# Linear attention in a decoder: score products per 64-token chunk, two chunks of a tile on two column groups of TensorE

## The edit

From the second head on (`after` is 0 for scores of the first head alone) each tile's product is cut in two: keys and queries of one chunk each, 64 columns of weights and 64 of moving data. The first chunk's result goes to partitions 0 to 63 and columns 0 to 63 of the tile, the second's to partitions and columns 64 to 127. The blocks off the diagonal are no longer written; they keep what the first head left, and the mask turns it to zero. The order of the work, the waits and all other engines' instructions are as before.

```diff
@@ -1966,9 +1966,11 @@
                         pe.wait_ge(masked, 2 * g + n - 1)
                     else:
                         pe.wait_ge((kvt_ok, kvn_ok)[n], 2 - n)
+                    wide = CHUNK if after else P
                     for t in range(4 * n, 4 * n + 4):
-                        ins = mm(SC[n][:, t % 4, :], qkT[:, 1, t * P:t * P + P], qkT[:, 0, t * P:t * P + P],
-                                 start=True, stop=True)
+                        for c in range(0, P, wide):
+                            cols = slice(t * P + c, t * P + c + wide)
+                            ins = mm(SC[n][c:c + wide, t % 4, c:c + wide], qkT[:, 1, cols], qkT[:, 0, cols], start=True, stop=True)
                     ins.then_inc(sc_mm, 1)
```

## What the kernel has to compute

```python
qc, kc, gvc = (to_chunks(qn), to_chunks(kn), to_chunks(gv))      # chunks of c = 64 tokens
attn = jnp.einsum('bnhid,bnhjd->bnhij', qc, kc)
dist = jnp.clip(pos[None, :] - pos[:, None], 0.0, None)
decay = jnp.exp(-0.1 * dist)
causal = pos[None, :] <= pos[:, None]
mask = jnp.where(causal, decay, 0.0)
out = jnp.einsum('bnhij,bnhjd->bnhid', attn * mask, gvc)
out = out.transpose(0, 1, 3, 2, 4).reshape(B, L, nh * d)
gate = jax.nn.silu(hs @ og_w.T)
out = out * gate
return out @ o_w.T + o_b
```

## The kernel as it stood

| what | before |
|---|---|
| time, median of 3 | 918.42 us (918.01 to 919.23) |
| profiled execution, its time and its span | 918.67 us, 916.9 us |
| TensorE matmul busy | 877.0 us (96%), 5636 instructions |
| TensorE weight load busy | 742.6 us (81%) |
| VectorE, ScalarE, GpSimd busy | 605.3, 480.2, 356.1 us |
| granted TensorE clock, mean | 0.995 of full |

### Profiler output for the unedited kernel

The page is one execution under the profiler, slowest core; times in us unless marked ns, Lnnn a source line. Parts: engine busy times, 40 slices in busy tenths (PEclk is TensorE's granted clock), DMA queues, the critical chain, the costliest instruction groups (busy, mean ns, idle before and its releaser), DMA issues.

```text
span 916.9 us, 16767 instructions
## 1 busy us (share of the span) xinstructions
PE 877.0 (96%) x5636; PEld 742.6 (81%) x5636; DVE 605.3 (66%) x1622; ACT 480.2 (52%) x1568; POOL 356.1 (39%) x304
## 2 busy tenths in 40 slices
PE   4999999999999999999899999899999999999997
PEld 4889999999999888787666666577777767789997
DVE  6577677776775375543467777666677653478887
ACT  3655665656653012243787783466666574443332
POOL 2233333343331010002465585667776663711000
PEclk9999999999999999999999999999999999999999
DMA  4112111120134100610000000000100110000000
GB/s 135 33 32 65 31 43 51 31 63 31 33 138 145 70 1 25 274 35 1 1 1 2 1 2 1 1 0 2 67 27 5 43 47 1 1 1 13 12 11 12
DMA packets 12278, 34.12 MB, mean 37 GB/s; under 512 B 2680, under 2 KB 7800, under 8 KB 11200
## 3 DMA queue, kind: packets, MB, share of 16 engines
q1 hardware_dynamic: 12224, 33.42, 10.7%
HBM read 32.36 MB, written 1.05 MB: 36 GB/s over the span
## 4 chain that ended last, share of the span: by engine, by line
PE 79%; DVE 9%; ACT 6%; issue 3%; POOL 3%; DMA 0%; SPq 0%; DVEq 0%; POOLq 0%
PE bank L1934 14%; PE bank L2356 6%; PE bank L2464 6%; PE bank L2044 5%; PE bank L1946 4%; PE bank L2392 4%; PE bank L2424 3%; PE bank L1982 3%; PE bank L2546 3%; PE bank L1970 3%; PE bank L2416 3%; PE bank L1957 3%; PE bank L2405 3%; ACT work L1723 2%; PE bank L2448 2%
## 5 line engine op out<-in xcount | busy, mean ns | idle before, releaser
L711 POOL TENSOR_TENSOR norm<-norm,half 128x8 f32<-128x8 f32 x32 | 52.6, 1644 | 142.3 <-DVE norm L931 142.3
L1934 PE MATMUL bank<-W_hi,H_hi 128*128 128x384 f32 x256 | 94.0, 367 | 0.7 <-DVE H_lo L915 0.7
L807 POOL TENSOR_TENSOR work<-work,l_rc 128x512 f32<-128x512 f32 x64 | 65.4, 1045 | 68.3 <-DVE l_rc L1288 68.3
L1934 PE MATMUL bank<-W_lo,H_hi 128*128 128x384 f32 x256 | 86.9, 340 | 0.0
L1934 PE MATMUL bank<-W_hi,H_lo 128*128 128x384 f32 x256 | 86.7, 339 | 0.0
L1769 ACT ACTIVATE work<-bank,l_nm 128x256 f32<-128x256 f32 x128 | 59.0, 473 | 49.6 <-DVE l_nm L1282 49.2
L763 POOL TENSOR_TENSOR work<-work,a_rc 128x512 f32<-128x512 f32 x64 | 65.3, 1042 | 40.7 <-DVE a_rc L1221 40.5
L1282 DVE TENSOR_REDUCE l_nm<-bank 128x2 f32<-128x512 f32 x64 | 41.2, 686 | 39.7 <-PE bank L2405 39.7
L1519 ACT COPY work<-bank 128x512 f32<-128x512 f32 x64 | 37.7, 589 | 55.2 <-PE bank L1957 55.2
L688 POOL TENSOR_TENSOR ln_r<-ln_var,half 128x2 f32<-128x2 f32 x24 | 16.8, 699 | 127.7 <-DVE ln_var L882 127.5
L1723 ACT ACTIVATE work<-bank,a_nm 128x256 f32<-128x256 f32 x128 | 60.4, 506 | 6.9 <-DVE a_nm L1217 6.6
(11 more groups left out here) (276 smaller groups left out, 2627.1 us busy)
## 6 DMA issues: line engine op xcount, KB each, us to landing
HN<-in_w_head SPq DMA_DIRECT2D x14, 512.0 KB, 3.3
work<-in_qkv_b SPq DMA_DIRECT2D x16, 192.0 KB, 3.9
o_w<-in_o_w SPq DMA_DIRECT2D x1, 2048.0 KB, 10.5
big<-in_wq SPq DMA_DIRECT2D x1, 2048.0 KB, 11.6
o_w<-in_wo_T SPq DMA_DIRECT2D x1, 2048.0 KB, 16.6
big<-in_e_gu SPq DMA_DIRECT2D x1, 2048.0 KB, 7.4
work<-in_wkc SPq DMA_DIRECT2D x1, 1536.0 KB, 7.6
big<-in_qr_T SPq DMA_DIRECT2D x1, 1536.0 KB, 6.3
```

Source lines behind the costliest of these rows:

```text
L711: nc.gpsimd.tensor_tensor(norm[:, 1, a, :], norm[:, 0, a, :], half[:, 0:NT], ALU.pow).then_inc(ss_pow, 1)
L807: nc.gpsimd.tensor_tensor(l_p[:, n], l_p[:, n], l_rc[:, n, :].unsqueeze(2).broadcast_to([P, TB, S]), ALU.mult).then_inc(lp_ok, 1)
L1934: ins = mm(PJ[t % 3][:, 0:3 * D0], x_part[:, k, cols], w_part[:, j, k, 0:3 * D0], start=(k == 0 and m == 0), stop=(k == KT - 1 and m == 2))
```

## A guess before measuring

TensorE was taken to bound the head loop; 16 x 0.053 + 0.32 + some 0.06 makes 1.23 us a head instead of 1.70, and fifteen heads save 7.1 us, giving 911.3 us, range 908.0 to 915.5.

## Measured

Change in run time: -0.87%.

| what | before | after |
|---|---|---|
| time, median | 918.67 us (918.01 to 919.23) | 910.09 us (908.73 to 913.59) |
| ratio to before, over all runs | | 0.9913, 95% interval 0.9893 to 0.9933 |
| profiled execution, time and span | 918.67, 916.9 us | 910.26, 908.4 us |
| matmul records, busy | 5636, 877.0 us | 5876, 868.7 us |
| weight load records, busy | 5636, 742.6 us | 5876, 729.6 us |

The medians differ by 8.6 us; by the interval of the ratio the changed kernel is faster by 6.2 to 9.8 us.

A forecast was written before the change was run, and what follows sets the result against it.

The forecast's parts named there:

- The bound: Head loop: TensorE is busy 98.78 of 99 us, so score time gained or lost moves the end nearly one for one.
- no new wait: Value products: VectorE's masks keep their size and come over a microsecond earlier, so no wait takes the gain back.
- The main cause: A head's scores: 32 passes of 64 columns gain only if two column groups run side by side; singly 1.70 us, nothing saved.
- The sum: One head's scores: 16 x 0.053 + 0.32 + some 0.06 gives 1.23 us, 0.47 less than 1.70.
- streaming: A head's scores: 16 pairs of 64-column passes at 0.053 us each.
- going into and out of grouping: Around and inside a head's scores: what grouping adds, together about 0.32 us, read at another grouped block.
- gaps: Between the short pairs of a head's scores: some 0.06 us.
- The step into the block: Ahead of a head's scores: 0.21 us instead of 0.12, as read ahead of another grouped block.
- The term that was too large is the step behind it: After a head's scores: 0.66 instead of about 0.60 us, as read from the transposes after another grouped block.
- 0.17: Inside the block: read from another grouped block that takes 1.87 us where its 8 pairs stream 1.70.
- the forecast 7.1: Whole kernel: fifteen heads, the first keeping full tiles, save 15 x 0.47 = 7.1 us.
- The rival: A head's scores: short 64-column loads do not overlap, 2.18 us a head, 925.6 us in all; chance of slower 0.07.

## Afterwards

### Why the prediction was right

It said 911.3 us (908.0 to 915.5); the measured times are 910.09 us and, in a second comparison, 913.23 us, against 918.67 and 918.10 us before.

**The bound.** The prediction took TensorE as the bound of the head loop, with no slack on the way to the end. That held: it is busy 95.78 of 96 us after, and the rest of the program, from the last score matmul on, takes 620.8 us after and 620.6 before. It also held that no new wait would take the gain back: none of the value products waited.

**The main cause.** Two products on different column groups (halves of TensorE's columns, one writing partitions 0 to 63 and the other 64 to 127) run side by side, loads as well as matmuls. After, a head's scores are 32 passes of 64 columns that begin in pairs, a pair every 0.06 us, and the block takes 1.08 us instead of 1.70. With both chunks of a tile sent to one column group, all else equal, the passes went singly, also 0.06 us apart, the block took 2.01 us and the kernel 927.09 us, slower than before. With the second chunk's products left out altogether the block still took 1.07 us and the kernel 909.24 us. So cutting the tile in two brings nothing by itself (32 x 64 columns are as many as 16 x 128, and on one group they took longer); the second group carries its half for free. The Trainium skill, page "TensorEngine Tiling (Array Packing)", section "Tiling Modes", says of tiles that "Different tiles can execute LdWeights and Matmul in parallel"; by that rule the trace agrees, two loads and two matmuls start by 192.62 us. The Trainium skill, page "TensorE: Matmul & The Clock Gate", section "The mechanism", says instead that loads overlap matmuls under way only where the row group differs. Here all passes use all 128 rows and the loads still overlap, so the measurement decides against that sentence as it stands. It did so before the change too, without column groups: in 99 us of the head loop loads were busy for 94.19 us and matmuls for 98.78.

**The sum.** Predicted for a head was 0.85 us of streaming, 0.32 for going into and out of grouping and 0.06 for gaps, 1.23 us in place of 1.70. Measured in the same terms it is 1.08 us for the block and 0.09 + 0.02 us around it, 1.19, and a saving of 0.51 instead of 0.47 us. The step into the block was read rightly from another place that uses groups (0.09 us more there and here). The term that was too large is the step behind it, 0.02 us instead of 0.06. Inside the block two misses cancel, which is luck: a pair costs 0.059 us (eight pairs more made the block 0.47 us longer), so 16 take 0.94 us where 0.85 + 0.06 was put, and 0.14 us are left where 0.17 was. Fifteen heads give 7.7 us; from the first head's scores to the end the profiled runs differ by 868.8 - 861.1 = 7.7 us. With eight of the fifteen heads cut it was 4.3 us, and with eight more pairs a head the kernel took 917.45 us against 918.72 beside it, ratio 0.9998 over all runs. The Trainium skill, page "TensorEngine Tiling (Array Packing)", section "Tiling Modes", says that changing the mode drains TensorE; that fits the longer steps, 0.09 us in and 0.02 us out, but no run here separates a drain from a load that comes late.

**What the range had to hold beyond the sum.** Two things that the prediction did not name move single runs by more than its error. First, the start of the program: the first head's scores, the same in all kernels, began between 46.5 and 48.9 us in the profiled runs; 0.8 us of the 8.5 us between the two spans is that. Second, the clock behind the heads: some time after an idle 1.30 us TensorE is granted 1.2 instead of 2.4 GHz, for about 3.4 us in the profiled run of the kernel before and in one of the changed kernel, and for 10.2 us in another of the changed kernel, whose span is 3.2 us longer. The five runs of the changed kernel with a mean clock of 0.994 or 0.995 took 909.8 us in the mean, the five with 0.991 took 913.3 us; none of the 31 runs of the kernel before whose clock is on record has a mean below 0.993. At 0.994 and 0.995 alone the kernel before took 918.1 us in the mean of ten runs, so 8.3 us separate the two. Taken as they came, the ten runs of the changed kernel took 911.6 us in the mean and the thirteen of the kernel before beside them 918.4, 6.8 us less. So the 8.6 us of the first comparison and the 4.9 us of the second lie on either side of the forecast 7.1, and part of how near the first came is luck. Why the changed kernel had the lower clock in half of its runs was not settled. With eight of the fifteen heads cut, eight of twelve runs had 0.991 or less; with the block padded back to nearly its old length, three of twelve had 0.991 or 0.992; and so had three of four runs of the slower kernel with both chunks on one group, so a shorter head loop is not what it takes.

**The rival.** That narrow loads would not overlap and the kernel take 925.6 us did not happen; but it was well priced, since forcing both chunks onto one group gave 2.01 us a block (2.18 expected with the steps around it, 2.12 measured) and 923.1 to 928.6 us.

### What to carry to other kernels

Where TensorE is the bound and a product is block-diagonal, cutting it in two pays only if the two halves lie on different column groups, and in full only if they alternate in program order: block 1.08 us alternating, 1.47 us with four of one group before four of the other, 2.01 us on one group, 1.70 us uncut. Here the second of these kept 0.115 of the 0.515 us a head. Price a change of this kind by columns per group, about 0.06 us for a pair of 64-column fp32 passes, plus some 0.25 us a block for grouping (1.19 less 16 x 0.059 here, about 0.1 of it in the steps into and out of the block), which wants long blocks. When two comparisons of one kernel differ by more than a per-block reading allows (8.6 and 4.9 us here), compare their mean clocks and measure between two fixed points of the trace before looking for a cause in the change.

### What the runs showed of the hardware

- A second column group costs nothing that shows at this size: 16 passes on one group and 32 on two both show 1.15 us from first start to last end, loads included.
- TensorE overlaps groups also when they do not alternate, but only in part: with four products of one group ahead of four of the other the 32 passes took 1.47 us, 0.39 more than alternating and 0.54 less than singly.
- The same kernel can get the low clock for 3.4 us or for 10.2 us behind the same 1.30 us of idle time; the runs with the lower mean clock took 3.5 us more. The profiled kernel before shows the same idle time, up to 380.4 us, and about 3.4 us of low clock from 384.8 us on. With the first chunks of four tiles ahead of their second chunks it was 6.8 us, with both chunks on one group 10.2.
